# Reordering the front stage of a two-layer adaLN kernel on eight cores

## The chip, the cores and the metric

The kernel runs on the 8 cores of one Trainium2 chip as one program with one launch. Each of four batches is shared by two cores. The metric is the device time of the slowest core in microseconds. Each core has TensorE (matmuls), VectorE, ScalarE (activation functions), GpSimd and SyncE, which run their own instruction streams and wait for one another through semaphores.

## What is computed

Two transformer layers, each with a modulated layernorm, an attention and a feed-forward block with blockwise FP4 rounding. The change touches only the preparation of the first layer's attention, whose reference is:

```python
q = hidden_states @ q_w.T; k = hidden_states @ k_w.T; v = hidden_states @ v_w.T
w_raw = hidden_states @ w1.T @ w2.T
xp = jnp.pad(w_raw, ((0, 0), (K - 1, 0), (0, 0)))                 # K = 3
w_raw = jax.nn.silu(sum((xp[:, i:i + t, :] * conv_w[:, i] for i in range(K))))
w5 = w_raw.reshape(b, t, HKV, 2 * R, HD)
Ah, Bh = w5[:, :, :, 0::2, :], w5[:, :, :, 1::2, :]
theta = omega * pos + phi
Wdir = Ah * jnp.cos(theta)[..., None] + Bh * jnp.sin(theta)[..., None]
Wdir = Wdir * jax.lax.rsqrt(jnp.sum(Wdir * Wdir, -1, keepdims=True) + 1e-06)
beta = jax.nn.sigmoid(hidden_states @ bt_w.T + bt_b) * 2.0
```

Here `hidden_states` is the modulated layernorm of a batch of 512 tokens by 128 features; there are 32 heads of 8 features.

## The kernel before

`program` calls one function for each stage: `start`, `sweep`, `path_attention`, `project_out0`, `feed_forward`, `full_attention`, `feed_forward`, `store`. Each opens a block in which every engine has its own hand-ordered list of instructions; a block ends when all engines have finished theirs, so the end of `start` is a barrier ahead of `sweep`.

In `start` a tile is 128 partitions by 512 tokens in float32. The 32 heads make two groups (`NG = 2`) of 128 rows. The wide tensor `cv` has four tiles: 0 and 1 are A of groups 0 and 1, 2 and 3 are B; they are made in the order `CONV = (0, 2, 1, 3)`, so that a group's pair comes together. A matmul with 512 columns in float32 shows as two passes in the trace.

The engines' lists, in their order:

- SyncE issues the loads (lines 290 to 300), the later stages' weights last (`LATER`). GpSimd issues `pos` and `om_ph` (305, 306), clears buffers, makes `theta` (313) and the inverse deviation of the layernorm (213, 215), then the cosine's angle in eleven operations (317 to 325): turns, rounded by adding and subtracting a large constant, three multiples of them taken away from `theta`, a quarter turn added and a clamp. After it come the set-up of `pick`, `same8`, `crossed` and, for each group, of `seen` and `pairs` (330 to 340), which `sweep` uses.
- TensorE makes the modulation rows (349), transposes `h` (378), makes `low` (382), then by `project(n, j, k)` (355) the queries, keys and beta rows of both groups in the two banks `q0` and `q1`, by `widen(n)` (361) the four tiles of `w_raw` in the two banks `wide0` and `wide1`, and by `values(half)` (368) the values, both halves in the one bank `vp`. The order is query 0, query 1, wide 0, wide 1, key 0, key 1, wide 2, beta 0, beta 1, wide 3, values 0, values 1. A projection waits until the bank it writes has been read (`q_read`), a wide product from the third on until the convolution two back is done (`conv_ready`), and `values(1)` until the first half has been copied (`v_read`). Behind them stand the group sums of the squares (399), one for each group, and three more modulation products.
- ScalarE copies `hT` (413) and `low` (415), scales the queries into `seen` (418), copies the keys (422), makes beta with two Sigmoids (425), both tables with two Sins (429), four Silus in place (432), copies the values half by half (435), makes the squares of `w` (439), and copies the modulation rows and the keys once more (407, 446). A table load of ScalarE is placed ahead of a function that the loaded tables don't have.
- VectorE does the layernorm (222 to 241), the sine's angle (460 to 464), the convolution of each wide tile in three operations (471 to 473: newest token by `c2`, the one before by `c1`, the one before that by `c0`), and for each group the product of A and cosine (479, into `part`), of B and sine (480) and their sum `w` (481). Then beta times `w` (486), and for each group the tail: group sum plus 1e-6 (491), reciprocal (492) and product into `bw` (494).

`step` is a helper that makes an engine wait for its own last operation.

Of the kernel before, what the change touches and what calls it, by code (L numbers as in the profile page):

```python
# [17 lines left out]
ALU = mybir.AluOpType  # L18
# [156 lines left out]
class Names:  # L175
# [11 lines left out]
    def sem(self, name):  # L187
        return self.ctx.enter_context(self.nc.semaphore(f"{self.stage}_{name}"))
# [56 lines left out]
def start(nc, a, keep):  # L245

    with ExitStack() as ctx:
# [16 lines left out]
        turn_part, sine_turns = rn[:, 0, :], rn[:, 1, :]  # L264
# [11 lines left out]
        angles_ready = [sem("cosine_ready"), sem("sine_ready")]  # L276
# [10 lines left out]
        with nc.Block() as block:  # L287
# [15 lines left out]
            def _(pool):  # L303
# [13 lines left out]
                step(nc.gpsimd.tensor_scalar(turns[:], theta[:], 1.0 / TWO_PI, 0.25, ALU.mult, ALU.add))  # L317
                step(nc.gpsimd.tensor_scalar(turns[:], turns[:], ROUND, None, ALU.add))
                step(nc.gpsimd.tensor_scalar(turns[:], turns[:], ROUND, None, ALU.subtract))
                cosine = angle[:, 0, :]  # L320
                for n, piece in enumerate((PI_A, PI_B, PI_C)):
                    step(nc.gpsimd.tensor_scalar(turn_part, turns[:], -piece, None, ALU.mult))
                    step(nc.gpsimd.tensor_tensor(cosine, turn_part, cosine if n else theta[:], ALU.add))
                step(nc.gpsimd.tensor_scalar(cosine, cosine, np.pi / 2, -PI_IN, ALU.add, ALU.max))
                nc.gpsimd.tensor_scalar(cosine, cosine, PI_IN, None, ALU.min).then_inc(angles_ready[0], 1)
# [17 lines left out]
            def _(pe):  # L343
# [40 lines left out]
                project(0, 1, 1)  # L384
                pe.wait_ge(low_ready, 1)
                widen(0)
                widen(1)
                project(1, 0, 2)
                project(1, 1, 3)
                widen(2)  # L390
                project(3, 0, 4)
                project(3, 1, 5)
                widen(3)
# [10 lines left out]
            def _(act):  # L404
# [11 lines left out]
                for g in range(NG):  # L416
# [3 lines left out]
                for g in range(NG):  # L420
                    act.wait_ge(q_done, NG + g + 1)
                    nc.scalar.copy(keep["k"][g][:], by_place(qb[g][:])).then_inc(q_read, 1)
                for g in range(NG):
                    act.wait_ge(q_done, 2 * NG + g + 1)
                    nc.scalar.activation(placed(beta[:, g, :]), by_place(qb[g][:]), ACT.Sigmoid, bias=w["bt_b"][:, g:g + 1])\
                        .then_inc(q_read, 1)
                for k in (1, 0):
                    act.wait_ge(angles_ready[k], 1)
                    nc.scalar.activation(cos_sin[:, k, :], angle[:, k, :], ACT.Sin).then_inc(tables_ready, 1)
                for n in range(4):  # L430
                    act.wait_ge(conv_ready, n + 1)
                    nc.scalar.activation(cv[:, CONV[n], :], cv[:, CONV[n], :], ACT.Silu).then_inc(silu_ready, 1)
# [16 lines left out]
            def _(vec):  # L449
# [9 lines left out]
                vec.wait_ge(theta_ready, 1)  # L459
                step(nc.vector.tensor_scalar(sine_turns, theta[:], 1.0 / TWO_PI, ROUND, ALU.mult, ALU.add))  # L460
                step(nc.vector.tensor_scalar(sine_turns, sine_turns, ROUND, None, ALU.subtract))
                for n, piece in enumerate((PI_A, PI_B, PI_C)):
                    step(nc.vector.scalar_tensor_tensor(sine, sine_turns, -piece, sine if n else theta[:], ALU.mult, ALU.add))
                nc.vector.tensor_scalar(sine, sine, -PI_IN, PI_IN, ALU.max, ALU.min).then_inc(angles_ready[1], 1)
                vec.wait_ge(proj_in, 16 * 5)
                for n in range(4):

                    vec.wait_ge(wide_done, n + 1)
                    k, bank = CONV[n], wide[n % 2]
                    c0, c1, c2 = (w["conv"][:, k, i:i + 1] for i in range(3))  # L470
                    step(nc.vector.tensor_scalar(cv[:, k, :], bank[:], c2, None, ALU.mult))
                    step(nc.vector.scalar_tensor_tensor(cv[:, k, 1:T], bank[:, 0:T - 1], c1, cv[:, k, 1:T], ALU.mult, ALU.add))
                    nc.vector.scalar_tensor_tensor(cv[:, k, 2:T], bank[:, 0:T - 2], c0, cv[:, k, 2:T], ALU.mult, ALU.add)\
                        .then_inc(conv_ready, 1)
                for g in range(NG):

                    vec.wait_ge(silu_ready, 2 * g + 2)
                    vec.wait_ge(tables_ready, 2)
                    nc.vector.tensor_tensor(part[:, g, :], cv[:, g, :], cos_sin[:, 0, :], ALU.mult).then_inc(dve, 1)
                    step(nc.vector.tensor_tensor(wraw[:, g, :], cv[:, 2 + g, :], cos_sin[:, 1, :], ALU.mult), 2)  # L480
                    nc.vector.tensor_tensor(keep["w"][g][:], by_place(wraw[:, g, :]), by_place(part[:, g, :]), ALU.add)\
                        .then_inc(w_raw, 1)
# [974 lines left out]
```

## Time and profile before

| | |
|---|---|
| three runs | 434.36, 435.67, 445.32 us; median 435.67 us |
| the profiled execution | 436.33 us, span of its slowest core (core 7) 434.6 us |
| spans of the eight cores in it | 427.8 to 434.6 us |
| mean granted TensorE clock, core 7 | 0.888 of full speed |
| busy on core 7 | TensorE 352.5, VectorE 344.2, ScalarE 186.4, GpSimd 145.0 us |
| `start` on core 7 | 0 to 49.6 us of the span |

The profile is one execution; busy times are summed over each engine. The granted clock is 1.00 at 2.4 GHz and 0.50 at 1.2 GHz. Times in the timeline are microseconds from the start of the core's span. A row of the timeline merges neighbouring instructions of one line ("x4"), gives their start and how long they took together, and in brackets how long the engine had idled before and who ended it.

### The profile page before, as it was taken

The numbers are of one execution on the slowest core, as the hardware profiler recorded it, in microseconds if no ns is written. First come the engines' busy times: TensorE is split into PE (matmuls) and PEld (weight loads), VectorE is DVE, ScalarE is ACT, GpSimd is POOL, SyncE is SP. The second block draws the span as 40 slices with busy tenths as digits, with TensorE's granted clock in tenths as the row PEclk, the third lists the DMA queues.
The fourth block names the chain that finished last, engine by engine and source line by source line (L and its number), as shares of the span: only waits on it lengthen the run. The fifth ranks groups of instructions, "written<-read, shape, count | busy, mean of one in ns | idle before, by whom it ended". The sixth has DMA issues, their size and how long they took to land. (4 is left out here: it accounts for less than half of the span.)

```text
span 434.6 us, 7804 instructions; the slowest of 8 cores (427.8 to 434.6 us)
## 1 busy us (share of the span) xinstructions
PE 352.5 (81%) x2774; PEld 199.8 (46%) x2774; DVE 344.2 (79%) x781; ACT 186.4 (43%) x538; POOL 145.0 (33%) x171
## 2 busy tenths in 40 slices
PE   1676686775699898999999999659769989998684
PEld 0222344442565555555555555434535444555442
DVE  3688799998887979988988888677956767866683
ACT  1274100003366666676867857013113466554120
POOL 7980256762568756463233640010010000000000
PEclk9995589998855899999999999866699999999859
DMA  7920000000000000000000000000000000000000
GB/s 176 289 91 1 1 2 0 0 0 0 3 2 2 3 2 2 4 2 2 2 2 2 2 2 2 2 0 0 0 3 1 0 0 2 0 2 2 1 1 14
DMA packets 3754, 6.69 MB, mean 15 GB/s; under 512 B 1611, under 2 KB 2635, under 8 KB 3499
## 3 DMA queue, kind: packets, MB, share of 16 engines
q1 hardware_dynamic: 3603, 5.92, 4.6%
q8 instruction: 23, 0.38, 0.4%
q0 software_dynamic: 112, 0.26, 0.3%
q14 instruction: 16, 0.13, 0.1%
HBM read 6.05 MB, written 0.13 MB: 14 GB/s over the span
## 5 line engine op out<-in xcount | busy, mean ns | idle before, releaser
L771 PE MATMUL path_s<-keep_z,path_bdq 64*64 64x8 f32 (+62 forms) x504 | 78.5, 425 | 5.8 <-ACT keep_prob L847 5.6
L763 PE MATMUL path_z<-keep_z,path_bdh 64*64 64x8 f32 (+61 forms) x496 | 72.4, 417 | 3.8 <-DVE path_bdq L719 3.8
L847 ACT ACTIVATE keep_prob<-path_s,path_nmax 128x8 f32<-128x8 f32 (+42 forms) x128 | 61.1, 479 | 24.2 <-DVE path_nmax L862 23.0
L714 DVE COPY keep_probT<-path_t 128x128 f32<-128x128 f32 (+3 forms) x128 | 56.6, 483 | 13.4 <-PE path_t L781 13.4
L862 DVE TENSOR_REDUCE path_nmax<-path_s 128x1 f32<-128x8 f32 (+42 forms) x128 | 54.9, 429 | 4.4
L781 PE MATMUL path_t<-keep_ident,keep_prob 128*128 128x128 f32 x320 | 53.6, 300 | 0.7 <-DVE keep_probT L714 0.7
L835 ACT COPY keep_z<-path_z 128x8 f32<-128x8 f32 (+61 forms) x124 | 43.1, 370 | 24.1 <-PE path_z L763 22.6
L719 POOL TENSOR_TENSOR path_bdh<-keep_seen,keep_same 128x256 f32<-128x256 f32 x31 | 26.7, 860 | 70.0 <-PE path_s L771 60.2
L781 PEld LDWEIGHTS path_t<-keep_ident,keep_prob 128*128 128x128 f32 x320 | 35.6, 148 | 24.2 <-ACT keep_prob L847 12.9
L608 PE MATMUL sweep_v<-keep_probT,keep_same 128*128 128x512 f32 (+7 forms) x64 | 30.4, 606 | 19.2 <-DVE keep_probT L541 19.0
L763 PEld LDWEIGHTS path_z<-keep_z,path_bdh 64*64 64x64 f32 x496 | 31.1, 155 | 26.7 <-issue 15.0
L771 PEld LDWEIGHTS path_s<-keep_z,path_bdq 64*64 64x64 f32 x504 | 30.0, 153 | 12.1 <-ACT keep_prob L847 11.0
L591 POOL TENSOR_TENSOR sweep_kprod<-keep_moved,keep_w 128x64 f32<-128x64 f32 (+6 forms) x14 | 18.9, 1348 | 34.8 <-SPq L534 17.8
L1266 ACT ACTIVATE att_prob<-att_s,att_nmax 128x512 f32<-128x512 f32 x32 | 21.7, 683 | 19.8 <-DVE att_nmax L1317 19.8
L1285 POOL COPY att_wide<-att_rinv 128x256 f32<-128x256 f32 x8 | 3.2, 400 | 72.3 <-DVE att_rinv L1321 72.3
L719 POOL TENSOR_TENSOR path_bdq<-keep_seen,keep_same 128x256 f32<-128x256 f32 x31 | 27.1, 875 | 0.0
L578 ACT COPY keep_z<-keep_moved 128x512 f32<-128x512 f32 x4 | 4.1, 1134 | 52.7 <-DVE keep_moved L563 52.7
L847 ACT ACTIVATION_READ_ACCUMULATOR keep_prob<-path_s,path_nmax 128x1 f32 x128 | 24.9, 195 | 0.0
L798 PE MATMUL path_o<-keep_probT,keep_v 128*32 128x128 f32 (+3 forms) x640 | 24.5, 287 | 0.3 <-DVE keep_probT L714 0.3
L608 PEld LDWEIGHTS sweep_v<-keep_probT,keep_same 128*128 128x128 f32 x64 | 11.7, 220 | 27.8 <-DVE keep_probT L541 20.2
L860 DVE COPY path_s<-keep_lg 128x8 f32<-128x8 f32 x128 | 20.6, 161 | 3.0 <-PE path_s L771 2.1
L1317 DVE TENSOR_REDUCE att_nmax<-att_s 128x2 f32<-128x1024 f32 x16 | 19.5, 1222 | 4.3 <-PE att_s L1181 4.2
(230 smaller groups left out, 651.5 us busy)
## 6 DMA issues: line engine op xcount, KB each, us to landing
keep_wqkvT<-in_wqkvT SPq DMA_DIRECT2D x1, 1536.0 KB
keep_wg<-in_wg SPq DMA_DIRECT2D x1, 704.0 KB
start_qkvb<-in_qkvb SPq DMA_DIRECT2D x1, 512.0 KB, 6.4
keep_b_v<-in_b_v SPq DMA_DIRECT2D x1, 512.0 KB
keep_woT<-in_woT SPq DMA_DIRECT2D x1, 512.0 KB
start_wmod<-in_wmod SPq DMA_DIRECT2D x2, 192.0 KB, 6.5
start_wmod<-in_wmod SPq DMA_DIRECT2D x1, 384.0 KB, 7.8
keep_wd<-in_wd SPq DMA_DIRECT2D x1, 352.0 KB
```

Of the source, the lines that this page charges most:

```text
L608: ins = nc.tensor.matmul(ps_v[g][:, lo:c0 + BANK, :].rearrange("p c n -> p (c n)"), keep["same"][:], prod[g][:, lo:c0 + BANK, :].rearrange ...
L714: nc.vector.tensor_copy(probT[r][kb % 2][:, 0:j, i % BCH, :], ps_t[n % 2][:, 0:j * P].rearrange("p (j f) -> p j f", f=P))\
L719: return eng.tensor_tensor(dst[:].rearrange("p c (h d) -> p c h d", d=HD), src[:, :, k * BCH:(k + 1) * BCH].rearrange("p d c -> p c d").un ...
L763: ins = nc.tensor.matmul(ps_z[n % 2][rows, 0:C * i], bdh[r][i // BCH % 2][rows, i % BCH, :], now[rows, :], start=True, stop=True)
L771: ins = nc.tensor.matmul(ps_s[n % 3][rows, 0:C * i], bdq[r][i // BCH % 2][heads, i % BCH, :], now[heads, :], start=True, stop=True)
L781: ins = nc.tensor.transpose(ps_t[n % 2][:, j * P:(j + 1) * P], prob[r][i % BCH][:, j * P:(j + 1) * P], keep["ident"][:])
L798: ins = nc.tensor.matmul(ps_o[q0:q0 + QH * HD, (r * OCH + at) * QH * C:(r * OCH + at + BCH) * QH * C] .rearrange("p (c f) -> p c f", c=BCH ...
L835: nc.scalar.copy(z[r][(i + 1) % 2][:, 0:C * i], ps_z[n % 2][:, 0:C * i]).then_inc(z_copied, 1)
L847: nc.scalar.activation(prob[r][i % BCH][:, 0:size(i)], ps_s[n % 3][:, 0:size(i)], ACT.Exp, bias=nmax[:, col:col + 1], accum_out=rsum[:, co ...
L860: nc.vector.tensor_copy(ps_s[n % 3][:, C * i:size(i)], lg[r][:, C * i:size(i)]).then_inc(own_in, 1)
L862: nc.vector.tensor_reduce(nmax[:, col:col + 1], ps_s[n % 3][:, 0:size(i)], AX_X, ALU.max, negate=True).then_inc(max_done, 1)
L1266: nc.scalar.activation(prob[n % 2][k][:], ps_s[n % 2][:, k, :], ACT.Exp, bias=nmax[:, n, k:k + 1], accum_out=rsum[:, n, k:k + 1]).then_inc ...
```

## The change

- **Angles.** GpSimd now makes only the whole turns of `theta`, in two operations. VectorE takes the three multiples away and clamps. The cosine comes from the half angle, cos = 1 - 2 sin²(angle / 2): ScalarE takes Sin with scale 0.5 and Sin of the same angle, and GpSimd squares the first in a product and maps it with -2 and 1. Both Sins now stand behind the copy of `low` in ScalarE's list, ahead of the queries.
- **Convolution.** Its first term (times `c2`) is a scaled copy of the bank by ScalarE, `scale_newest`, interleaved with the copies of queries and keys. VectorE waits for it and does the two other terms.
- **TensorE's order** is query 0, wide 0, wide 1, query 1, wide 2, key 0, wide 3, key 1, beta 0, beta 1, values 0, values 1.
- **ScalarE's order** behind the copies: the four Silus, the two Sigmoids, the values, the squares.
- **Products.** A times cosine is GpSimd's, ahead of its set-up work; VectorE does B times sine and waits for `part_ready` before the sum.

No transfer is added, removed or moved. The diff, cut to its core:

```diff
@@ GpSimd
-                step(nc.gpsimd.tensor_scalar(turns[:], theta[:], 1.0 / TWO_PI, 0.25, ALU.mult, ALU.add))
-                step(nc.gpsimd.tensor_scalar(turns[:], turns[:], ROUND, None, ALU.add))
-                step(nc.gpsimd.tensor_scalar(turns[:], turns[:], ROUND, None, ALU.subtract))
-                cosine = angle[:, 0, :]
-                for n, piece in enumerate((PI_A, PI_B, PI_C)):
-                    step(nc.gpsimd.tensor_scalar(turn_part, turns[:], -piece, None, ALU.mult))
-                    step(nc.gpsimd.tensor_tensor(cosine, turn_part, cosine if n else theta[:], ALU.add))
-                step(nc.gpsimd.tensor_scalar(cosine, cosine, np.pi / 2, -PI_IN, ALU.add, ALU.max))
-                nc.gpsimd.tensor_scalar(cosine, cosine, PI_IN, None, ALU.min).then_inc(angles_ready[0], 1)
+                step(nc.gpsimd.tensor_scalar(turns[:], theta[:], 1.0 / TWO_PI, ROUND, ALU.mult, ALU.add))
+                nc.gpsimd.tensor_scalar(turns[:], turns[:], ROUND, None, ALU.subtract).then_inc(turns_ready, 1)
+
+                pool.wait_ge(tables_ready, 2)
+                step(nc.gpsimd.tensor_tensor(angle[:, 0, :], cos_sin[:, 0, :], cos_sin[:, 0, :], ALU.mult))
+                nc.gpsimd.tensor_scalar(cos_sin[:, 0, :], angle[:, 0, :], -2.0, 1.0, ALU.mult, ALU.add).then_inc(cosine_ready, 1)
+                pool.wait_ge(cosine_ready, 1)
+                for g in range(NG):
+                    pool.wait_ge(silu_ready, 2 * g + 2)
+                    nc.gpsimd.tensor_tensor(part[:, g, :], cv[:, g, :], cos_sin[:, 0, :], ALU.mult).then_inc(part_ready, 1)
...
@@ TensorE
                 project(0, 0, 0)
-                project(0, 1, 1)
                 pe.wait_ge(low_ready, 1)
                 widen(0)
                 widen(1)
+                project(0, 1, 1)
+                widen(2)
                 project(1, 0, 2)
+                widen(3)
                 project(1, 1, 3)
-                widen(2)
                 project(3, 0, 4)
                 project(3, 1, 5)
-                widen(3)
                 values(0)
                 values(1)
...
@@ ScalarE
+                act.wait_ge(angle_ready, 1)
+                nc.scalar.activation(cos_sin[:, 0, :], angle[:, 1, :], ACT.Sin, scale=0.5).then_inc(tables_ready, 1)
+                nc.scalar.activation(cos_sin[:, 1, :], angle[:, 1, :], ACT.Sin).then_inc(tables_ready, 1)
+
+                def scale_newest(n):
+                    act.wait_ge(wide_done, n + 1)
+                    nc.scalar.activation(cv[:, CONV[n], :], wide[n % 2][:], ACT.Copy, scale=w["conv"][:, CONV[n], 2:3])\
+                        .then_inc(conv_scaled, 1)
...
+                scale_newest(0)
+                scale_newest(1)
+                keep_queries(0)
+                keep_queries(1)
+                scale_newest(2)
+                keep_keys(0)
+                scale_newest(3)
+                keep_keys(1)
+                for n in range(4):
+                    act.wait_ge(conv_ready, n + 1)
+                    nc.scalar.activation(cv[:, CONV[n], :], cv[:, CONV[n], :], ACT.Silu).then_inc(silu_ready, 1)
                 for g in range(NG):
                     act.wait_ge(q_done, 2 * NG + g + 1)
                     nc.scalar.activation(placed(beta[:, g, :]), by_place(qb[g][:]), ACT.Sigmoid, bias=w["bt_b"][:, g:g + 1])\
                         .then_inc(q_read, 1)
-                for k in (1, 0):
-                    act.wait_ge(angles_ready[k], 1)
-                    nc.scalar.activation(cos_sin[:, k, :], angle[:, k, :], ACT.Sin).then_inc(tables_ready, 1)
-                for n in range(4):
-                    act.wait_ge(conv_ready, n + 1)
-                    nc.scalar.activation(cv[:, CONV[n], :], cv[:, CONV[n], :], ACT.Silu).then_inc(silu_ready, 1)
...
@@ VectorE
-                vec.wait_ge(theta_ready, 1)
-                step(nc.vector.tensor_scalar(sine_turns, theta[:], 1.0 / TWO_PI, ROUND, ALU.mult, ALU.add))
-                step(nc.vector.tensor_scalar(sine_turns, sine_turns, ROUND, None, ALU.subtract))
+                vec.wait_ge(turns_ready, 1)
                 for n, piece in enumerate((PI_A, PI_B, PI_C)):
-                    step(nc.vector.scalar_tensor_tensor(sine, sine_turns, -piece, sine if n else theta[:], ALU.mult, ALU.add))
+                    step(nc.vector.scalar_tensor_tensor(sine, turns[:], -piece, sine if n else theta[:], ALU.mult, ALU.add))
...
-                    vec.wait_ge(wide_done, n + 1)
+                    vec.wait_ge(conv_scaled, n + 1)
...
-                    step(nc.vector.tensor_scalar(cv[:, k, :], bank[:], c2, None, ALU.mult))
...
-                    nc.vector.tensor_tensor(part[:, g, :], cv[:, g, :], cos_sin[:, 0, :], ALU.mult).then_inc(dve, 1)
-                    step(nc.vector.tensor_tensor(wraw[:, g, :], cv[:, 2 + g, :], cos_sin[:, 1, :], ALU.mult), 2)
+                    step(nc.vector.tensor_tensor(wraw[:, g, :], cv[:, 2 + g, :], cos_sin[:, 1, :], ALU.mult))
+                    vec.wait_ge(part_ready, g + 1)
```

## Rows read from the trace of the kernel before

**Rows 1.** The head of the page.

```profile
span 434.6 us, 7804 instructions; the slowest of 8 cores (427.8 to 434.6 us)
```

**Rows 2.** Timeline of VectorE on core 7: start, duration (us), engine, line, what, idle before.

```profile
36.72 1.08 DVE L481 TENSOR_TENSOR keep_w<-start_wraw,start_part 128x512 f32<-128x512 f32 x1
...
40.04 0.69 DVE L491 TENSOR_SCALAR start_rn<-start_tp 128x512 f32<-128x512 f32 x1 [1.03 <-PE start_tp L399]
...
49.88 1.72 DVE L541 TENSOR_TENSOR keep_probT<-keep_seen,keep_bw 128x576 f32<-128x576 f32 x2 [0.33 <-PEq L287]
```

**Rows 3.** Timeline of ScalarE on core 7, 17 to 39 us.

```profile
17.30 0.57 ACT L415 COPY start_low<-start_lowp 32x512 f32<-32x512 f32 x1 [2.07 <-PE start_lowp L382]
...
25.06 1.28 ACT L425 ACT_TABLE_LOAD   x1
26.56 0.69 ACT L425 ACTIVATE start_beta<-start_q,start_bt_b 128x512 f32<-128x512 f32 x1 [0.22 <-PE start_q L355]
...
28.12 1.28 ACT L429 ACT_TABLE_LOAD   x1
29.42 1.15 ACT L429 ACTIVATE start_cos_sin<-start_angle 128x512 f32<-128x512 f32 x2
30.59 1.28 ACT L432 ACT_TABLE_LOAD   x1
31.88 2.19 ACT L432 ACTIVATE start_cv<-start_cv 128x512 f32<-128x512 f32 x4
33.97 0.56 ACT L435 COPY keep_v<-start_vp 128x512 f32<-128x512 f32 x1
36.70 0.59 ACT L435 COPY keep_v<-start_vp 128x512 f32<-128x512 f32 x1 [2.16 <-PE start_vp L368]
37.18 1.29 ACT L439 ACTIVATE start_sq<-keep_w 128x512 f32<-128x512 f32 x2
```

**Rows 4.** Timeline of TensorE's matmuls on core 7, 17 to 40 us.

```profile
17.19 3.40 PE L355 MATMUL start_q<-start_hT,start_qkvb 128*128 128x512 f32 x4
20.52 1.98 PE L361 MATMUL start_wide<-start_low,start_w2T 32*128 32x512 f32 x4
...
28.36 1.13 PE L368 MATMUL start_vp<-start_qkvb,start_hT 128*128 128x256 f32 x4
34.59 2.07 PE L368 MATMUL start_vp<-start_qkvb,start_hT 128*128 128x256 f32 x4 [5.10 <-ACT keep_v L435]
37.96 2.04 PE L399 MATMUL start_tp<-start_sq,keep_same 128*128 128x512 f32 x2 [1.30 <-ACT start_sq L439]
```

**Rows 5.** Timeline of VectorE on core 7: end of the angle, first convolution.

```profile
17.89 0.72 DVE L464 TENSOR_SCALAR start_angle<-start_angle 128x512 f32<-128x512 f32 x1
21.75 0.75 DVE L471 TENSOR_SCALAR start_cv<-start_wide,start_conv 128x512 f32<-128x512 f32 x1 [3.15 <-PE start_wide L361]
22.54 0.75 DVE L472 SCALAR_TENSOR_TENSOR start_cv<-start_wide,start_conv,start_cv 128x511 f32<-128x511 f32 x1
23.32 0.75 DVE L473 SCALAR_TENSOR_TENSOR start_cv<-start_wide,start_conv,start_cv 128x510 f32<-128x510 f32 x1
```

**Rows 6.** Timeline of GpSimd on core 7, 12 to 32 us.

```profile
12.52 1.65 POOL L319 TENSOR_SCALAR start_turns<-start_turns 128x512 f32<-128x512 f32 x1
...
19.29 1.26 POOL L323 TENSOR_TENSOR start_angle<-start_rn,start_angle 128x512 f32<-128x512 f32 x1
...
27.07 0.21 POOL L330 MEMSET keep_pick<- 128x136 f32 x1
...
31.13 0.95 POOL L340 MEMSET keep_probT<- 128x1024 f32 x1
```

**Rows 7.** Busy times and granted clock (last but two) in windows, core 7.

```profile
33.00:34.00 1.00, 0.00 (x0) 0.00 (x0) 0.94 (x2) 1.00 (x4) 0.00 (x0) 0.87 0.00 0
```

**Rows 8.** The same on core 1.

```profile
30.00:31.00 1.00, 0.44 (x3) 0.04 (x1) 0.93 (x3) 0.99 (x3) 1.00 (x2) 1.00 0.00 0
31.00:32.00 1.00, 0.00 (x0) 0.00 (x0) 0.74 (x1) 0.98 (x2) 1.00 (x3) 0.78 0.00 0
```

More of the change, by code:

```diff
@@ L263, in start @@
         wraw = m.sb("wraw", [P, NG, T])
-        turn_part, sine_turns = rn[:, 0, :], rn[:, 1, :]
         by_place = lambda ap: ap.rearrange("p (c i) -> p i c", i=C)
@@ L275, in start @@
             "cond_ready", "wide_ready", "mod_done", "mod_copied", "angle_steps", "theta_ready", "tables_ready"))
-        angles_ready = [sem("cosine_ready"), sem("sine_ready")]
+        angle_ready, turns_ready, cosine_ready, part_ready, conv_scaled = (sem(n) for n in (
+            "angle_ready", "turns_ready", "cosine_ready", "part_ready", "conv_scaled"))
         h_ready, hT_done, hT_ready, low_done, low_ready = (sem(n) for n in (
@@ L415, in _, with keep_queries @@
                 nc.scalar.copy(low[:], lowp[0:LOWR, :]).then_inc(low_ready, 1)
-                for g in range(NG):
+                act.wait_ge(angle_ready, 1)
[5 more added lines that the diff above has]
+                        .then_inc(conv_scaled, 1)
+                def keep_queries(g):
                     act.wait_ge(q_done, g + 1)
@@ L419, in _, with keep_keys @@
                         .then_inc(q_read, 1)
-                for g in range(NG):
+                def keep_keys(g):
                     act.wait_ge(q_done, NG + g + 1)
                     nc.scalar.copy(keep["k"][g][:], by_place(qb[g][:])).then_inc(q_read, 1)
+                scale_newest(0)
[9 more added lines that the diff above has]
+                    nc.scalar.activation(cv[:, CONV[n], :], cv[:, CONV[n], :], ACT.Silu).then_inc(silu_ready, 1)
                 for g in range(NG):
@@ L458, in _ @@
                 sine = angle[:, 1, :]
-                vec.wait_ge(theta_ready, 1)
-                step(nc.vector.tensor_scalar(sine_turns, theta[:], 1.0 / TWO_PI, ROUND, ALU.mult, ALU.add))
-                step(nc.vector.tensor_scalar(sine_turns, sine_turns, ROUND, None, ALU.subtract))
+                vec.wait_ge(turns_ready, 1)
                 for n, piece in enumerate((PI_A, PI_B, PI_C)):
-                    step(nc.vector.scalar_tensor_tensor(sine, sine_turns, -piece, sine if n else theta[:], ALU.mult, ALU.add))
-                nc.vector.tensor_scalar(sine, sine, -PI_IN, PI_IN, ALU.max, ALU.min).then_inc(angles_ready[1], 1)
+                    step(nc.vector.scalar_tensor_tensor(sine, turns[:], -piece, sine if n else theta[:], ALU.mult, ALU.add))
+                nc.vector.tensor_scalar(sine, sine, -PI_IN, PI_IN, ALU.max, ALU.min).then_inc(angle_ready, 1)
                 vec.wait_ge(proj_in, 16 * 5)
                 for n in range(4):
-                    vec.wait_ge(wide_done, n + 1)
+                    vec.wait_ge(conv_scaled, n + 1)
                     k, bank = CONV[n], wide[n % 2]
-                    c0, c1, c2 = (w["conv"][:, k, i:i + 1] for i in range(3))
-                    step(nc.vector.tensor_scalar(cv[:, k, :], bank[:], c2, None, ALU.mult))
+                    c0, c1 = (w["conv"][:, k, i:i + 1] for i in range(2))
                     step(nc.vector.scalar_tensor_tensor(cv[:, k, 1:T], bank[:, 0:T - 1], c1, cv[:, k, 1:T], ALU.mult, ALU.add))
```

## Prediction

> **What bounds the kernel now.** I read the page's head first, then the timeline of the front stage engine by engine on the slowest core, core 7, and last the granted clock in windows. Every line of the change lies in the function `start`, ahead of a barrier that all engines share. The profiled execution spans 434.6 us [rows 1] and took 436.33 us by its own time, so 1.7 us lie around the span; the median of the three runs shown is 435.67 us. The front stage ends with VectorE's last product into `bw` at 49.55 us, and after 0.33 us at the barrier `sweep` opens at 49.88 [rows 2]. A microsecond won ahead of that barrier is a microsecond of the total, and the stage is 11% of the span. That alone bounds the change: 2% of the time is 8.7 us, more than a sixth of the stage.
>
> What ends the stage is a tail that the change does not touch. VectorE waits 1.03 us for the group sums of TensorE, then runs from 40.04 to 49.55 us: twice an addition, a reciprocal and a product, 9.51 us [rows 2]. So I follow back what sets 40.04. The sums (two passes for the first bank, 37.96) follow ScalarE's first Square at 37.18 [rows 3, 4]. That Square has two predecessors. Its data, `w` of group 0, was there before 36.02, since VectorE had gone on to group 1, whose last product (0.69) ended just ahead of that group's addition at 36.72 [rows 2]. But ScalarE works in order, and the Square stands behind the copy of the second half of the values (36.70), which waits for TensorE's second `values` (34.59 to 36.66), which waits for ScalarE's first copy out of the same bank (33.97) [rows 3, 4]. That copy's data lay ready since 29.49; it was late because its queue was full of the four Silus. The chain is therefore ScalarE's queue up to the first value copy, then a fixed 3.21 us to the Square (33.97 to 37.18), then 2.86 us to VectorE's tail, then the tail.
>
> This is the point on which the forecast turns: the change makes `w` ready much earlier, but the Square won't start until the value copies are through, and the change puts the two Sigmoids with their table load ahead of them.
>
> **The change part by part**, on core 7.
>
> Angles. Before, GpSimd worked out the cosine's angle in eleven operations and VectorE the sine's. Now GpSimd makes only `turns` (two operations), VectorE does three steps and a clamp, and both ScalarE Sins start from one angle. The old third step on `turns` ended at 14.17 [rows 6]; the new one has one operation fewer ahead of it. VectorE's angle was done at 18.61 with two more operations than now [rows 5], so no later than that. ScalarE reads it after the copy of `low`, done at 17.87 [rows 3]: even at 18.61 the two Sins (1.15) end at 19.76. What comes next on ScalarE is the first scaling, which can't start before 20.8 (below). Cost nothing; the cover is TensorE's work up to 20.8. It is gone if the angle comes after 19.65, and then every microsecond of delay counts, since the scaling stands behind the Sins in the same queue.
>
> Wide products. Before, both query projections stood first: four passes from 17.19 to 20.59, the first at the lower clock [rows 4]. Now the first wide product takes the place of the second projection and is done at 20.6 where it was done at about 21.5. No DMA moves.
>
> Convolution. The first of three terms goes from VectorE (0.75) to ScalarE with a pointer operand; the nearest row is ScalarE's own pass over the same shape with a pointer operand, the Sigmoid with its bias, 0.69 [rows 3, 5], which I take; 0.56, the value copy without one, is the lower bound. First scaling 20.83 to 21.52 (0.24 from matmul end to reader, as 21.51 to 21.75 [rows 4, 5]), then two VectorE steps of 0.78 and 0.75: the first convolution is done at 23.1 instead of 24.07. The third wide product waits for it (23.4), and from there TensorE sets the pace with 0.95 to 1.0 us for each pair of passes (1.98 for four, and 0.07 of overlap with what follows, as at 20.52 to 20.59 [rows 4]): third wide product to 24.4, first key projection to 25.35, fourth wide product to 26.3, second key projection to 27.3. ScalarE's last key copy, which stands ahead of the Silus, runs from 27.5 to 28.1. The last convolution (scaled by 27.2, two steps, 28.75) is ready before the fourth Silu's turn at 29.75. So the Silus start at 28.1 if no load lies ahead of them, where they started at 31.88: 3.8 us earlier, or 2.5 us with a load of 1.28.
>
> Cosine products. VectorE's 0.69 becomes a GpSimd product; the nearest row, the same shape with two inputs, is 1.26 [rows 6]. Group 0: second Silu done 29.2, GpSimd to 30.6, addition of 1.10 to 31.7. Group 1: GpSimd to 31.9, VectorE's sine product to 32.4, addition to 33.5. The first Square doesn't start before 35.96 (below): 4.3 us of cover for group 0, 3.1 us for group 1, measured to that group's own Square. A trade of VectorE's 0.69 for 1.26, at nothing. The two operations that turn the half-angle Sin into the cosine (one like the 1.26 row, one map, bounded by the 1.65 of the slowest one-input row) end by 23.5, five microseconds ahead of their use.
>
> By the Trainium skill (SBUF — State Buffer, the shared port pair), a GpSimd operation that reads SBUF and a VectorE operation with two SBUF inputs shut each other out for a whole instruction. By that rule the sine product would stand behind the cosine product and each addition would come some 0.7 us later; the cover above swallows it, so the sum is the same by row and by rule.
>
> GpSimd's set-up of `pick`, `same8`, `seen` and `pairs` took from 27.07 to 32.08 and now starts after 31.9: done about 37, hidden under the tail; `sweep` needs it at 49.88. Its cover is 12 us.
>
> Sigmoids, and the sum. They were done before the Silus, in time nobody waited for. Now a load (1.28) and two Sigmoids (0.60 and 0.69) stand between the last Silu and the first value copy: 30.2 + 1.28 + 1.29 gives 32.75, where it was 33.97 [rows 3]. Of the 3.8 us won at the Silus 2.57 are given back and 1.2 are left. With TensorE at its lower clock, as before, the 3.21, 2.86 and 9.51 us behind it stay, the stage ends 1.2 us earlier, and 436.33 becomes 435.1; against the median, 435.67 - 1.2 = **434.5 us**.
>
> Table loads. Before, tables were loaded for the first Silu (ahead of these rows), then for Sigmoid, Sin and Silu again. The rows show that Sigmoid's tables lack Sin and that those loaded for Sin lack Silu; they also show Silu's tables serving Copy and Square without a load [rows 3]. Whether the tables loaded for the very first Silu hold Sin no row shows, since Sin never followed them. If they do, neither Sin nor the second Silu loads (0); if they don't, both load: the one ahead of Sin is hidden (17.87 + 1.28 + 1.15 = 20.3, just under 20.83), the one ahead of the Silus costs 1.28. I take no load, since these tables are shown to hold at least two functions besides Silu and those of Sigmoid none that was asked for next, and keep 1.28 for the range; it is a choice, with a chance of its own below.
>
> The Trainium skill (ScalarE: Activation LUTs, What ACT_TABLE_LOAD costs) gives a switch 1.28 us plus a drain of 1.38. The rows have 28.12 to 29.42 from load to Sin with no gap [rows 3], so the measurement decides; by the page's figure the Sigmoid switch on the chain would cost 1.38 more and the gain would be gone (its mechanism, with the price that the rows allow, is rival 6).
>
> **The rivals.**
> 1. *Two loads fewer, lower clock* (forecast): 434.5.
> 2. *The second `values` runs at the higher clock.* Before, TensorE idled 5.10 us ahead of it, its clock fell at 33.7, 4.2 us after the last matmul (29.49), and the four passes took 2.07 instead of 1.13 [rows 4, 7]. On core 1 it fell 1.1 us after the last matmul (30.44) [rows 8]. Now the first `values` ends at 30.3 and the second starts at 33.37, an idle of 3.1 us, between the two. If the clock is still up, 0.94 is saved, and up to 1.0 more if the first sum's two passes also run high: 432.5 to 433.6.
> 3. *Sin and Silu both reload*: 1.2 - 1.28, 435.8, no change.
> 4. *Slower: no two functions share tables.* Then Square, too, loads after the Sigmoids, between the last value copy and the first Square, on the chain: 435.8 + 1.28 = 437.0. Against it: Square ran on Silu's tables without a load. It makes the kernel slower only together with the reload of 3; alone it leaves 434.5 + 1.28 = 435.7.
> 5. *The products bind:* from 35.96 on, each microsecond by which `w` of group 0 is later counts in full. It takes 4.3 us more than the rows give; a GpSimd product of three times its row (2.5 us more) wouldn't do it, and five times (5.0 more) would leave 435.2.
> 6. *The switch drains the engine.* The idle time between the Sigmoids' load and the first Sigmoid was 0.22 us, and ended by TensorE [rows 3]; if it were the switch's own and came on top now, 434.7.
>
> **How the numbers follow.** Chances: 0.40 for 1, 0.27 for 2, 0.20 for 3, 0.06 for 4, 0.02 for 5 and 6, 0.05 for what I don't see (which core is slowest, and where its clock rises in `sweep`; the cores of this one run span 427.8 to 434.6 us). The range takes in 1 to 3 and 4 at its edge, with half a microsecond on the low side for the spread of the runs: 432.0 to 437.0. Faster by over 2% would need 8.7 us, slower likewise; no case gives it. 2% is also about what a measurement of this kernel can tell from no change. Faster by over 2% 0.01, within 2% 0.98, slower 0.01.
>
> **What would show each step.** ScalarE's loads in the front stage: two (forecast), four, or five. First Silu near 28.1 and first value copy near 32.75 in a core whose first query projection starts at 17.2. Square starting right behind the second value copy while `w` of both groups has been ready for 2 us or more: the queue, not the data, still binds. Second `values` 2.07 or 1.13 us. Tail of 9.5 us unchanged. I would be wrong if the Squares started on the arrival of `w`, or if the stage ended over 4 us earlier or any later relative to its first projection.

## The result: slower by half a percent

| | changed kernel | before |
|---|---|---|
| median of all runs | 438.07 us (434.52 to 453.15, 20 runs) | 436.0 us (434.36 to 456.77, 20 runs) |
| ratio of comparable runs | 1.005, 95% interval 1.0033 to 1.0066 | |
| profiled execution | 434.52 us, span 432.7 us (core 1) | 436.33 us, span 434.6 us (core 7) |
| the same pair again, another chip | 1.0034, interval 1.0011 to 1.0058 | |

The forecast was 434.5 us. The change costs about 2 us (by the ratio of the second chip 1.5) where it was to win 1.2. Comparable runs are those in which neither die of the chip ran slow as a whole, which happens in some executions of any kernel; every ratio and mean below goes by them. The profiled execution, of all runs, was the fastest of the twenty, so its span alone would have misled; what tells is how its eight cores differ.

The head of the changed kernel's page, which answers to [rows 1]:

```profile
span 432.7 us, 7796 instructions; the slowest of 8 cores (428.0 to 432.7 us)
```

First a core on which the forecast for ScalarE came nearly true. Timeline of ScalarE on core 1, which answers to [rows 3] (its first query projection starts at 16.90; at 17.19 there):

```profile
17.49 0.63 ACT L418 ACTIVATE start_cos_sin<-start_angle 128x512 f32<-128x512 f32 x1
18.02 0.61 ACT L419 ACTIVATE start_cos_sin<-start_angle 128x512 f32<-128x512 f32 x1
19.68 0.69 ACT L423 ACTIVATE start_cv<-start_wide,start_conv 128x512 f32<-128x512 f32 x1 [1.04 <-PE start_wide L362]
...
28.09 2.19 ACT L445 ACTIVATE start_cv<-start_cv 128x512 f32<-128x512 f32 x4
30.30 1.28 ACT L448 ACT_TABLE_LOAD   x1
31.60 1.27 ACT L448 ACTIVATE start_beta<-start_q,start_bt_b 128x512 f32<-128x512 f32 x2
32.75 0.59 ACT L452 COPY keep_v<-start_vp 128x512 f32<-128x512 f32 x1
34.56 0.59 ACT L452 COPY keep_v<-start_vp 128x512 f32<-128x512 f32 x1 [1.22 <-PE start_vp L369]
35.04 1.15 ACT L456 ACTIVATE start_sq<-keep_w 128x512 f32<-128x512 f32 x2
```

Neither Sin nor Silu loads tables any more; the only load is the Sigmoids'. Measured from the first query projection the Silus start after 11.2 us (forecast 10.9, before 14.7) and the first value copy after 15.85 us (forecast 15.6, before 16.8). The Squares follow the second value copy without a gap, 18.1 us after the first query projection where 18.8 was worked out. The tail of VectorE behind them, which answers to [rows 2], and the opening of `sweep`:

```profile
37.90 0.69 DVE L505 TENSOR_SCALAR start_rn<-start_tp 128x512 f32<-128x512 f32 x1 [1.56 <-PE start_tp L400]
...
47.74 1.71 DVE L555 TENSOR_TENSOR keep_probT<-keep_seen,keep_bw 128x576 f32<-128x576 f32 x2 [0.32 <-PEq L287]
```

Then TensorE on the same core, which answers to [rows 4], a core of the other kind (core 0) behind it:

```profile
16.90 1.69 PE L356 MATMUL start_q<-start_hT,start_qkvb 128*128 128x512 f32 x2
18.52 1.98 PE L362 MATMUL start_wide<-start_low,start_w2T 32*128 32x512 f32 x4
20.43 1.12 PE L356 MATMUL start_q<-start_hT,start_qkvb 128*128 128x512 f32 x2
22.07 1.12 PE L362 MATMUL start_wide<-start_low,start_w2T 32*128 32x512 f32 x2 [0.51 <-DVE start_cv L487]
23.12 1.12 PE L356 MATMUL start_q<-start_hT,start_qkvb 128*128 128x512 f32 x2
24.18 1.39 PE L362 MATMUL start_wide<-start_low,start_w2T 32*128 32x512 f32 x2
25.50 4.23 PE L356 MATMUL start_q<-start_hT,start_qkvb 128*128 128x512 f32 x6
29.56 1.03 PE L369 MATMUL start_vp<-start_qkvb,start_hT 128*128 128x256 f32 x4
33.39 1.13 PE L369 MATMUL start_vp<-start_qkvb,start_hT 128*128 128x256 f32 x4 [2.81 <-ACT keep_v L452]
```

```profile
16.57 2.08 PE L356 MATMUL start_q<-start_hT,start_qkvb 128*128 128x512 f32 x2
18.57 3.78 PE L362 MATMUL start_wide<-start_low,start_w2T 32*128 32x512 f32 x4
22.28 2.08 PE L356 MATMUL start_q<-start_hT,start_qkvb 128*128 128x512 f32 x2
24.29 2.07 PE L362 MATMUL start_wide<-start_low,start_w2T 32*128 32x512 f32 x2
26.29 2.08 PE L356 MATMUL start_q<-start_hT,start_qkvb 128*128 128x512 f32 x2
28.29 2.07 PE L362 MATMUL start_wide<-start_low,start_w2T 32*128 32x512 f32 x2
30.30 4.49 PE L356 MATMUL start_q<-start_hT,start_qkvb 128*128 128x512 f32 x6
```

A pair of passes takes 2.07 us on core 0 up to the last wide product, twice the 1.0 to 1.1 us at the upper level. On core 1 the clock reaches the upper level within the first query projection (its pair takes 1.69 us, core 0's 2.08) and falls again at 25. Windows of core 1 (the third number from the right is the granted clock):

```profile
24.00:25.00 1.00, 1.00 (x3) 0.29 (x2) 0.96 (x2) 0.59 (x1) 0.00 (x0) 0.95 0.38 144
25.00:26.00 1.00, 1.00 (x2) 0.50 (x2) 0.49 (x1) 0.40 (x1) 0.00 (x0) 0.50 0.16 59
...
28.00:29.00 1.00, 1.00 (x3) 0.41 (x2) 0.00 (x0) 1.00 (x3) 0.00 (x0) 0.84 0.00 0
```

The clock is at 1.2 GHz (0.50) while TensorE is busy for the whole of each microsecond (1.00, the first number with a count behind it). In the kernel before it stood at the upper level from 20.5 us on core 7, and on every core from the first wide pass at the latest, until after the last projection. On core 0 the clock column shows 1.00 up to 40 us although a pass takes 1.04 us up to 33: it shows nothing else before the first recorded fall. The passes' length is the surer sign.

What that makes of each core, from the first query projection to `sweep`'s first product on VectorE (a table worked out from the timelines of all eight cores, like all such figures below):

| | core by core, us | mean |
|---|---|---|
| before | 32.3, 33.0, 33.4, 32.0, 33.3, 33.1, 32.4, 32.7 | 32.8 |
| changed, first profile | 36.0, 30.8, 30.8, 30.8, 33.0, 30.8, 30.8, 30.8 | 31.7 |
| changed, second profile | 36.0, 33.0, 33.0, 36.0, 36.0, 30.8, 36.0, 35.8 | 34.6 |

There are three kinds of core: 30.8 (clock lost at 25: seven of sixteen), 33.0 (lost at 22: three) and 36 (upper level not granted before 33 to 34 us: six). The kind goes with when the clock first rises: within the first query projection on all seven of the first kind, within the first wide products on the three of the second. The metric is the slowest of eight cores. The mean core's span over all comparable runs hardly moved (431.5 and 432.2 us in the two sets; 431.8 before, measured beside the second), while the slowest core's mean went from 434.4 to 435.8 and 435.9. The spans also lie further apart: their standard deviation is 3.0 and 2.6 us, against 1.7 before. A core that is slow in `start` needn't be the slowest of all, as the later stages differ by several us from core to core too: in the first profile core 0 (36.0 us here) ended at 431.8 us, and core 1 (30.8) was the slowest with 432.7; in the second a core of the slow kind was (core 4, 435.4).

### The profile page after: what moved, and what is told of

Its sections match the earlier page's. It is cut to its first block and busy times, and to the rows that moved or that the text cites. A ratio compares the mean times of both kernels' runs of the same rounds, so it can differ in the third digit from the quotient of the medians.

```text
span 432.7 us, 7796 instructions; the slowest of 8 cores (428.0 to 432.7 us)
## 1 busy us (share of the span) xinstructions
PE 350.6 (81%) x2774; PEld 197.6 (46%) x2774; DVE 339.1 (78%) x773; ACT 186.2 (43%) x540; POOL 138.3 (32%) x166
## 5 line engine op out<-in xcount | busy, mean ns | idle before, releaser
L795 PEld LDWEIGHTS path_t<-keep_ident,keep_prob 128*128 128x128 f32 x320 | 35.5, 148 | 24.2 <-ACT keep_prob L861 12.7
L777 PEld LDWEIGHTS path_z<-keep_z,path_bdh 64*64 64x64 f32 x496 | 31.2, 155 | 26.6 <-issue 15.0
```

Source lines behind the costliest of these rows:

```text
L777: ins = nc.tensor.matmul(ps_z[n % 2][rows, 0:C * i], bdh[r][i // BCH % 2][rows, i % BCH, :], now[rows, :], start=True, stop=True)
L795: ins = nc.tensor.transpose(ps_t[n % 2][:, j * P:(j + 1) * P], prob[r][i % BCH][:, j * P:(j + 1) * P], keep["ident"][:])
```

## The experiments

Theory A: TensorE's new order, in which the four wide products, whose contraction has 32 rows, come early and close together, lets the granted clock fall. A1: it is the 32 rows; A2: it is the new short idle times (0.51 us ahead of the third wide product) and TensorE's dependence on the convolution. Theory B: it isn't TensorE's order.

### The changed kernel again

No edit.

> The changed kernel once more, for eight more cores. In its first profile TensorE's matmuls ran at the lower clock from about 25.5 to 29.5 us on six cores, and on two cores (0 and 4) for 8 to 17 us, although TensorE hardly idled; those two cores reached sweep 35.9 and 33.0 us after their first query projection, the six others after 30.8, the kernel before after 32.3 to 32.9. If the fall belongs to the change (theory A), every core shows it again and one to three cores lose 4 us or more. If it was chance in one execution (theory B), most cores keep 0.49 to 0.56 us a pass from 20 us on. Time 1.005 of before.

1.0034, interval 1.0011 to 1.0058. Seven of the eight cores were without the upper clock for 8 us or more, five of them from the start, where one to three had been expected; none kept it. Chance in one execution is ruled out, and the first profile was a lucky one.

### Only TensorE's order, on the kernel before

```diff
                 project(0, 0, 0)
-                project(0, 1, 1)
                 pe.wait_ge(low_ready, 1)
                 widen(0)
                 widen(1)
+                project(0, 1, 1)
+                widen(2)
                 project(1, 0, 2)
+                widen(3)
                 project(1, 1, 3)
-                widen(2)
                 project(3, 0, 4)
                 project(3, 1, 5)
-                widen(3)
```

> The kernel before with nothing changed but TensorE's order (query 0, wide 0, wide 1, query 1, wide 2, key 0, wide 3, key 1, beta 0, beta 1). Theory A (the order with the four wide products, which contract over 32 rows, ahead and between the projections lets the clock fall): passes of 1.0 us somewhere between 20 and 31 us on most cores, and 1.00 to 1.01 of before, since ScalarE's and VectorE's later work hides part of it. Theory B (not TensorE's order, but the rest of the change or chance): passes of 0.49 to 0.56 us from 20 us on as before, and 0.998 to 1.002.

1.0175, interval 1.0145 to 1.0206: this one edit is worse than the whole change. Four cores ran at the lower level from the start, as this one (TensorE, core 3):

```profile
19.33 3.78 PE L361 MATMUL start_wide<-start_low,start_w2T 32*128 32x512 f32 x4
23.04 2.08 PE L355 MATMUL start_q<-start_hT,start_qkvb 128*128 128x512 f32 x2
25.05 2.07 PE L361 MATMUL start_wide<-start_low,start_w2T 32*128 32x512 f32 x2
```

From first query projection to `sweep` it took 35.0 to 35.1 us on the three cores that kept the clock once it rose, 36.0 on one that lost it late, and 40.8 to 41.2 on the four others. So the order costs two things: 2.3 us against the 32.8 of before even with the clock up, because ScalarE's last key copy, which stands ahead of everything else in its list, now waits for a projection behind the fourth wide product; and 6 us more without the clock. The expectation had the second in kind and too small, and the first not at all. The rest of the change takes the first back.

### The changed kernel with TensorE's old order

```diff
-                project(0, 0, 0)
-                pe.wait_ge(low_ready, 1)
-                widen(0)
-                widen(1)
-                project(0, 1, 1)
-                widen(2)
-                project(1, 0, 2)
-                widen(3)
-                project(1, 1, 3)
...
+                project(0, 0, 0)
+                project(0, 1, 1)
+                pe.wait_ge(low_ready, 1)
+                widen(0)
+                widen(1)
+                project(1, 0, 2)
+                project(1, 1, 3)
+                widen(2)
+                project(3, 0, 4)
+                project(3, 1, 5)
+                widen(3)
...
# ScalarE in the matching order: queries, scalings 0 and 1, keys, scalings 2 and 3
```

> The changed kernel with TensorE's order of before (query 0, query 1, wide 0, wide 1, key 0, key 1, wide 2, beta 0, beta 1, wide 3) and ScalarE's scalings and copies in the matching order. Theory A: the clock stays up from 20 to 30 us on all cores, no core loses 4 us, and the time is 0.994 to 0.999 of before. Theory B: about 1.005 of before as the changed kernel, slow cores as there.

0.9987, interval 0.9967 to 1.0007; on all eight cores the clock stays up from the first wide product to the last beta. TensorE on core 3:

```profile
19.64 1.98 PE L362 MATMUL start_wide<-start_low,start_w2T 32*128 32x512 f32 x4
21.55 1.98 PE L356 MATMUL start_q<-start_hT,start_qkvb 128*128 128x512 f32 x4
23.46 1.12 PE L362 MATMUL start_wide<-start_low,start_w2T 32*128 32x512 f32 x2
24.52 1.98 PE L356 MATMUL start_q<-start_hT,start_qkvb 128*128 128x512 f32 x4
```

Query projection to `sweep` 31.8 to 33.3 us, mean 32.4. The standard deviation of the cores' spans is back at 1.6 us. The loss is TensorE's order; without it the rest of the change is worth 0.4 us in the stage, and in time nothing that this measurement can tell from zero.

### The same order, the wide products over 128 rows

```diff
-        low = m.sb("low", [LOWR, T])
+        w["w2T"] = m.sb("w2T", [P, 4 * P])
+        low = m.sb("low", [P, T])
...
+                nc.vector.memset(w["w2T"][:], 0.0).then_inc(padded, 1)
+                nc.vector.memset(low[:], 0.0).then_inc(padded, 1)
...
-                nc.scalar.copy(low[:], lowp[0:LOWR, :]).then_inc(low_ready, 1)
+                nc.scalar.copy(low[0:LOWR, :], lowp[0:LOWR, :]).then_inc(low_ready, 1)
```

The load of `w2T` goes to its first 32 rows and waits for both memsets, as the copy of `low` does.

> The changed kernel, its order kept, but the wide products contract over 128 rows of which 96 are zero (both operands padded; same result, same count of passes; two memsets on VectorE at the start, w2T's load waits for them). If few rows in the array are what lets the clock fall (theory A1), passes stay at 0.49 to 0.56 us from 20 us on, though TensorE still idles 0.5 us ahead of the third wide product, and the time is 0.994 to 0.999 of before. If the short idle times are (theory A2), the clock falls near 25 us as in the changed kernel and the time is 1.003 to 1.007.

First run: 0.9959, interval 0.9911 to 1.0007, which includes 1. So it was run again:

> The changed kernel with padded wide products once more, for its time on a chip with more comparable runs. Theory A1: no core loses its clock between 21 and 29 us; sweep 30.0 to 31.4 us after the first query projection; time 0.993 to 0.998 of before, against 1.003 to 1.005 for the changed kernel. Had its first 0.996 been luck of the draw, 0.999 to 1.005 now.

0.994, interval 0.9918 to 0.9961. TensorE on core 3 of the first of the two:

```profile
16.96 2.08 PE L360 MATMUL start_q<-start_hT,start_qkvb 128*128 128x512 f32 x2
18.83 2.80 PE L366 MATMUL start_wide<-start_low,start_w2T 128*128 128x512 f32 x4
21.46 1.02 PE L360 MATMUL start_q<-start_hT,start_qkvb 128*128 128x512 f32 x2
23.17 1.13 PE L366 MATMUL start_wide<-start_low,start_w2T 128*128 128x512 f32 x2 [0.68 <-DVE start_cv L494]
24.13 1.02 PE L360 MATMUL start_q<-start_hT,start_qkvb 128*128 128x512 f32 x2
24.99 1.02 PE L366 MATMUL start_wide<-start_low,start_w2T 128*128 128x512 f32 x2
25.85 2.82 PE L360 MATMUL start_q<-start_hT,start_qkvb 128*128 128x512 f32 x6
```

The clock rises on each of the sixteen cores by the end of the first two wide products and stays through the projections, though on fourteen of them TensorE idles longer ahead of the third (0.56 to 0.71 against 0.51 us). The stage from query projection to `sweep` is 29.9 to 31.4 us, mean 30.3. A2 falls. Nothing that the result needs was changed: 96 rows of zeros turn 1.005 into 0.994.

Padding does a second thing. Where pairs follow one another without a wait, they start 0.86 us apart here (24.13, 24.99, 25.85), and 1.05 apart in the changed kernel, where 32 and 128 rows alternate (22.07, 23.12, 24.18 on its core 1), all at the upper clock. So part of the gain over the changed kernel is not the clock. And the idle time between the end of the tail and `sweep` is 0.7 us instead of 0.3, for which no cause was found.

### The same padding on the kernel before, in both orders

> The kernel before with only TensorE's order changed, as in the run that came out at 1.0175 of before, but the wide products padded from 32 to 128 rows with zeros. Theory A1 (few rows at work in the array let the clock fall): all cores keep 0.47 to 0.56 us a pass from about 21 us on, sweep starts 32 to 33 us after the first query projection on each core, and the time returns to 0.998 to 1.003 of before. Theory A2 (the idle time of 0.57 us ahead of the third wide product, or the dependence of TensorE on the convolution): three or more cores still at 1.0 us a pass for 10 us, and 1.01 to 1.02.

TensorE's order of the changed kernel with padding, nothing else. No ratio of times is on record. TensorE on core 1:

```profile
18.91 2.86 PE L365 MATMUL start_wide<-start_low,start_w2T 128*128 128x512 f32 x4
21.60 1.02 PE L359 MATMUL start_q<-start_hT,start_qkvb 128*128 128x512 f32 x2
23.31 1.12 PE L365 MATMUL start_wide<-start_low,start_w2T 128*128 128x512 f32 x2 [0.69 <-DVE start_cv L480]
```

The clock stayed up on all eight cores once it rose, as A1 has it, and the stage took 34.4 to 35.5 us, mean 35.1: the 6 us are gone, the 2.3 us of ScalarE's waiting key copy are not. The expected 32 to 33 us missed that second cost.

> The kernel before with only the padding of the wide products, its order kept. There the clock stood at its upper level all through the projections without it, so both theories expect the same passes (0.47 to 0.56) and 0.997 to 1.003 of before. It tells whether the padding has an effect of its own (two memsets, a load that waits for one, or a longer time at the upper clock later).

The kernel before with padding alone: clock in the projections as before, the stage 31.2 to 32.9 us, mean 32.2, 0.6 us less than without; this is what padding is worth where the clock has nothing to gain in the projections. No ratio of times is on record.

### What holds the Square back

Theory C: ScalarE's queue, with the value copies and TensorE's second half of the values between them. Theory D: the products `w`.

```diff
@@ ScalarE
-                for half in range(2): ... copy values
                 for g in range(NG): ... squares
+                for half in range(2): ... copy values
@@ TensorE
                 values(0)
-                values(1)
                 ... group sums
+                values(1)
```

On top of the padded kernel; no ratio of times is on record.

> The changed kernel with padded wide products, and in addition the squares and group sums are taken ahead of the value copies and the second half of the values (ScalarE: Silus, Sigmoids, squares, value copies; TensorE: values 0, sums, values 1). Theory C (ScalarE's queue, the value copies with TensorE's second half between them, is what holds the Square back, while w is ready 2 us earlier): the first Square starts right when w of group 0 comes, some 1.7 us earlier than in the padded kernel, the tail starts 1.3 to 2 us earlier, then set by VectorE's sums and bw. Theory D (the products w set the Squares, so that the order of the copies is worth nothing): the tail starts as in the padded kernel, 20.2 us after the first query projection.

The tail starts 18.45 us after the first query projection (mean; 20.15 and 19.95 in the two profiles of the padded kernel), and the Squares now wait for `w` alone. ScalarE on core 3:

```profile
32.97 0.63 ACT L457 ACTIVATE start_sq<-keep_w 128x512 f32<-128x512 f32 x1 [0.43 <-DVE keep_w L502]
34.73 0.63 ACT L457 ACTIVATE start_sq<-keep_w 128x512 f32<-128x512 f32 x1 [1.14 <-DVE keep_w L502]
...
45.25 0.48 ACT L412 COPY keep_mod<-start_pm 128x384 f32<-128x384 f32 x1 [1.80 <-PE start_pm L354]
```

C holds. The last row is the next bound: VectorE's tail ends at 45.43, ScalarE's last modulation copy at 45.73, so `sweep` gains 1.1 us (29.2 against 30.3) of the 1.6.

### The cosine products back on VectorE

```diff
-                for g in range(NG):
-                    pool.wait_ge(silu_ready, 2 * g + 2)
-                    nc.gpsimd.tensor_tensor(part[:, g, :], cv[:, g, :], cos_sin[:, 0, :], ALU.mult).then_inc(part_ready, 1)
...
+                    nc.vector.tensor_tensor(part[:, g, :], cv[:, g, :], cos_sin[:, 0, :], ALU.mult).then_inc(dve, 1)
...
```

VectorE now waits for the cosine instead of for the products.

With the queue as in the changed kernel (padded):

> The changed kernel with padded wide products, and only the cosine products put back on VectorE; squares and copies in the changed kernel's order. Theory C (the queue of value copies holds the Squares, so a product that is 0.8 us slower on GpSimd costs nothing): tail of VectorE 20.2 us after the first query projection as with the products on GpSimd (20.2 to 20.3 there), w of group 0 a microsecond earlier and unused, same time within 0.2%. Theory D: tail about 1 us earlier.

0.994, interval 0.9916 to 0.9964, the same as with the products on GpSimd; tail at 20.04 us against 19.95 in the second profile of the padded kernel. Hidden, as C says. With the squares first:

> The same, but the cosine products stay on VectorE. In the changed kernel one GpSimd product took 1.46 us and VectorE's addition beside the second 2.06 instead of 1.10 us; with the value copies out of the way this should show: w of group 1 about 1 us earlier, tail another 0.5 to 0.9 us earlier than with the products on GpSimd, sweep 28 us after the first query projection. If VectorE were the narrower engine (what the change assumes), it would come later instead. Time 0.990 to 0.995 of before.

Tail at 17.6 us against 18.45, `sweep` at 28.3 against 29.2: out of the queue's shadow the products on GpSimd cost 0.9 us. On the changed kernel's core 1 it looks like this (GpSimd, then VectorE):

```profile
29.39 2.92 POOL L326 TENSOR_TENSOR start_part<-start_cv,start_cos_sin 128x512 f32<-128x512 f32 x2 [8.93 <-ACT start_cv L445]
```

```profile
29.28 0.69 DVE L493 TENSOR_TENSOR start_wraw<-start_cv,start_cos_sin 128x512 f32<-128x512 f32 x1 [1.42 <-ACT start_cv L445]
31.20 2.06 DVE L495 TENSOR_TENSOR keep_w<-start_wraw,start_part 128x512 f32<-128x512 f32 x1 [1.23 <-POOL start_part L326]
33.18 0.73 DVE L493 TENSOR_TENSOR start_wraw<-start_cv,start_cos_sin 128x512 f32<-128x512 f32 x1
33.95 1.08 DVE L495 TENSOR_TENSOR keep_w<-start_wraw,start_part 128x512 f32<-128x512 f32 x1
```

A product takes 1.46 us on average (two in 2.92), and the addition that falls beside the second takes 2.06 where the other takes 1.08.

### All three together, and the old order without padding

> The version with all three (padded wide products, squares and sums first, cosine products on VectorE) once more for its time: sweep 27.2 to 30 us after the first query projection, 0.989 to 0.994 of before.

All three together (padded wide products, squares first, cosine products on VectorE): **0.9906, interval 0.9875 to 0.9937**, median 431.64 us. The stage takes 28.2 us on the mean core, from 26.8 to 29.7. The time is as expected, and the best here. The spans of the mean core follow the stage: against the kernel before they are 5.0 us shorter here (426.0 and 431.0 us; the stage 4.6), 2.7 with padding alone (the stage 2.6), and 0.5 in the old order (the stage 0.4).

> The changed kernel with TensorE's order of before (no padding), squares and sums ahead of the value copies, and the cosine products on VectorE. By theory A the clock stays up without padding, and by theory C the tail starts when w and bw allow: 19.5 to 20.5 us after the first query projection, sweep at 29.5 to 30.5, where the changed kernel in the old order had 32.3. Time 0.992 to 0.997 of before. If the value copies didn't matter, sweep stays at 32 and the time at 0.998.

Without padding, TensorE in the old order: 0.996, interval 0.9904 to 1.0016; stage 29.4 to 30.0 us, mean 29.7, clock up on all cores. The stage is as expected; the ratio's interval includes 1.

## Why the prediction was wrong

- **What bounds the stage: right.** ScalarE's queue up to the first value copy, then TensorE's second `values`, then the Square, then a tail that the change doesn't touch: 9.84 us from the tail's first row to `sweep` (37.90 to 47.74), as before. The experiment with the squares first shows it.
- **Angles, half-angle Sin, table loads, Sigmoids in front of the value copy: right.** The Sins ended at 18.63 with the first scaling at 19.68; two loads fewer, so rivals 3 and 4 fall; no idle time of its own behind the Sigmoids' load (30.30 to 31.58, first Sigmoid at 31.60), so rival 6 falls; the first value copy 15.85 us after the query projection where 15.6 was worked out. That holds on seven of sixteen cores.
- **The step that failed: "from there TensorE sets the pace with 0.95 to 1.0 us for each pair of passes".** The convolution's paragraph took the upper clock from [rows 4], rows of the *old* order, for the new one. No core kept it. On seven cores it was lost at 25 us, where it costs 0.3 us up to the Silus. There the clock rose again at 28 and was still up for the second `values` (1.13 instead of 2.07 us), which gives back 0.9: rival 2, which had a chance of 0.27, and these cores took 30.8 us. (In the padded kernel, where the clock is not lost and TensorE idles 3.15 us ahead of them, the second `values` take 1.13 us on eight of sixteen cores and up to 2.07 on the others.) On three cores it was lost at 22 and the stage took 33.0 us; on six it was not granted before 33 us and a pair took 2.07 us, 36.0 us for the stage. The forecast stage was 32.7 - 1.2 = 31.5.
- **The metric.** I worked out one core, and the changed kernel made the cores unlike: 30.8 to 36.0 us instead of 32.0 to 33.4. A maximum over eight cores grows with their spread, so a mean core that hardly moves (431.8 to 432.2 us) still gives a slower kernel (slowest core 434.4 to 435.9). That it is the slow kind that makes the maximum is shown for one of the two profiles only; the other executions have no timeline. "Which core is slowest" had a chance of 0.05 and no price; the price of a core at the lower clock through the projections could have been had from [rows 4]: the first query projection's passes take twice the later ones.
- **The cosine products: mis-sized, and hidden all the same.** 1.26 us was taken, from a row beside which VectorE idled; it measured 1.46 on average, with 1.0 us more on the addition. By the Trainium skill (SBUF — State Buffer, Who interferes with whom) a VectorE instruction with two SBUF inputs contends with a GpSimd instruction that reads SBUF. The row of 2.06 us agrees with it. The cover for group 1 was 0.6 us (35.03 to 35.6), not 3.1. Group 0's was 1.8 (33.26 to 35.04), not 4.3.
- **The range.** 432.0 to 437.0 left out a slowdown by the clock altogether; every rival on the clock took it from better to equal, and the one on the slow side was of the tables, which had nothing to do with it. Within 2% was right at 0.98.

## What to carry to other kernels

When matmuls are reordered, look where those with a short contraction come to stand: their durations in the old order are not theirs in the new one, and the clock may fall while the busy share says 1.00. Where such a matmul must stand early, pad its contraction with zero rows and measure; here it cost no pass time. And compare all cores stage by stage: with a metric that is the slowest of eight, a few slower cores can undo what the others gain, and a single profiled execution may show the lucky case.

## What the runs showed that was not expected

- The granted clock fell to 1.2 GHz, or stayed there up to 33 us, with TensorE busy for whole microseconds (1.00 of each from 25 to 29 us on core 1) when wide products over 32 rows stood early in the sequence; with the same products over 128 rows, 96 of them zero, it rose and stayed through the projections on all 56 cores profiled in the new order (seven profiles, that of the earlier kernel among them). By the Trainium skill (TensorE: Matmul & The Clock Gate, Part 1: The HAM clock gate) the gate follows how busy the array has recently been; busy time as the profile counts it doesn't tell that, as these rows show. How the rows enter was not tried beyond 32 and 128, nor with anything but zeros, and why the clock rises at one time on one core and at another on the next stays open.
- A pass over 32 rows and one over 128 take the same time at the same clock: 1.12 and 1.13 us for a pair with idle time ahead of it. But each change between 32 and 128 rows costs some 0.19 us in a row of pairs (1.05 against 0.86 us from pair to pair).
- The clock column stays at 1.00 on a core that has not been granted the upper level yet, until the first fall.
- Changing TensorE's order alone, in one stage that is 11% of the time, made the kernel before 1.75% slower.
